# A four-layer language-model tower on one core: order of the latent projections, number format of the slot list, and shape of the router's logit products

## The edit

The latent attention's loop does rotate(b-1) after the q and v projections of b, ahead of the k projection, instead of ahead of all three; ScalarE's copies follow that order. In the routers the logits are computed as 8 expert rows by 256 tokens (gate weights loaded, rows moving), copied out by ScalarE and transposed back. The one-hot tables of the slot list are bf16; the token number is split in two values, the first mixture's weight in three, and VectorE puts them together again. In the third mixture the table of rows gets a buffer of its own, and a buffer of the decay masks is shared in exchange.

```diff
@@ -506,12 +506,12 @@
 
     LO_CHUNKS = 4
 
-    def __init__(self, nc, ctx, sh, signals, name, kind, gate, bias, attn, rows, banks, keep, in_row=None):
+    def __init__(self, nc, ctx, sh, signals, name, kind, gate, bias, attn, rows, banks, keep):
         sb = lambda n, shape, dt=F32: ctx.enter_context(nc.sbuf_tensor(f"{name}_{n}", shape, dt))
         sem = lambda n: signals(f"{name}_{n}")
         self.sh, self.kind, self.gate, self.bias, self.attn, self.rows, self.keep = sh, kind, gate, bias, attn, rows, keep
         self.NH = NH = E * CAP // P if kind == "softmax2" else ROUTED_TILES * TB
-        self.NV = NV = 2 if kind == "sigmoid" else 1
+        self.NV = NV = 5 if kind == "sigmoid" else 2
         self.gw = sb("gw", [P, DC, E])
         self.bias_row = sb("bias", [P, E])
         self.stats, self.mv, self.rstd = ([sb(f"{n}{p}", shape) for p in range(2)] for n, shape in (
@@ -526,16 +526,21 @@
         self.earlier = sb("earlier", [P, P])
         self.w2 = sb("w2", [P, K, NT])
         self.base, self.tiles, self.ends = sb("base", [P, E]), sb("tiles", [P, E]), sb("ends", [P, E])
-        self.rank, self.ebase, self.valid, self.tf, self.hi, self.lo, self.token = (
-            sb(n, [P, KT]) for n in ("rank", "ebase", "valid", "tf", "hi", "lo", "token"))
+        self.rank, self.ebase, self.valid, self.tf, self.hi, self.lo = (
+            sb(n, [P, KT]) for n in ("rank", "ebase", "valid", "tf", "hi", "lo"))
         self.tidx, self.texp = sb("tidx", [1, ROUTED_TILES]), sb("texp", [1, ROUTED_TILES])
         self.tcmp = sb("tcmp", [1, ROUTED_TILES, E])
         self.row_iota, self.tile_iota = sb("row_iota", [P, P]), sb("tile_iota", [P, NH])
-        self.in_row = sb("in_row", [P, KT, P])[:] if in_row is None else in_row
-        self.in_tile = sb("in_tile", [P, KT, NV, NH])
+        self.in_row = sb("in_row", [P, KT, P], BF16)
+        self.in_tile, self.hit = sb("in_tile", [P, KT, NV, NH], BF16), sb("hit", [P, KT, NH], BF16)
+        self.parts = sb("parts", [P, NV, KT], BF16)
+        self.left = sb("left", [P, KT]) if NV > 2 else None
         self.source = sb("source", [P, NH], I32)
-        self.slot_weight = sb("slot_weight", [P, NH]) if NV == 2 else None
-        self.turned, self.p_logit, self.p_pos, self.p_tot, self.p_slot = banks(NV, NH)
+        self.slot_weight = sb("slot_weight", [P, NH]) if NV > 2 else None
+        self.places = sb("places", [P, NV, NH])
+        self.by_expert = [sb(f"by_expert{p}", [E, S]) for p in range(2)]
+        self.by_expert_ps, self.by_expert_ready = sem("by_expert_ps"), sem("by_expert_ready")
+        self.turned, self.p_logit, self.p_by_expert, self.p_pos, self.p_tot, self.p_slot = banks(NV, NH)
         (self.w_in, self.attn_cleared, self.attn_in, self.consts, self.var, self.rst, self.xn_ready, self.xn_stored,
          self.turned_ready, self.xT_ready, self.logit_ready, self.soft, self.softed, self.oh_ready, self.cum_ready,
          self.count_ready, self.tile_ready, self.row_ready, self.slot_ready, self.source_ready, self.experts_ready) = (
...
@@ -584,8 +590,18 @@
     def tensor_logits(self, pe):
         def logits(b):
             pe.wait_ge(self.xT_ready, b + 1)
+            if b >= 1:
+                pe.wait_ge(self.by_expert_ready, b)
+            for c in range(DC):
+                last = pe.matmul(self.p_by_expert, self.gw[:, c, :], self.xT[b if self.keep else b % 2][:, c, :],
+                                 start=(c == 0), stop=(c == DC - 1))
+            last.then_inc(self.by_expert_ps, 1)
+
+        def logits_by_token(b):
+            pe.wait_ge(self.by_expert_ready, b + 1)
             for t in range(ST):
-                last = project_rows(pe, self.p_logit[:, b * ST + t, :], self.xT[b if self.keep else b % 2], self.gw, t)
+                last = pe.transpose(self.p_logit[:, b * ST + t, :], self.by_expert[b % 2][:, t * P:(t + 1) * P],
+                                    self.sh.ident[0:E, 0:E])
             last.then_inc(self.logit_ready, 1)
 
         pe.wait_ge(self.w_in, 16 * self.W_DMAS)
@@ -594,9 +610,13 @@
             if b >= 2:
                 pe.wait_ge(self.xT_ready, b - 1)
             turn(pe, self.turned[b % 2], self.xn[:, b * ST:(b + 1) * ST, :], self.sh.ident[:]).then_inc(self.turned_ready, 1)
+            if b >= 2:
+                logits_by_token(b - 2)
             if b >= 1:
                 logits(b - 1)
+        logits_by_token(B - 2)
         logits(B - 1)
+        logits_by_token(B - 1)
 
     def tensor_counts(self, pe):
         pe.wait_ge(self.oh_ready, 1)
@@ -618,10 +638,19 @@
         for b in range(B):
             a.wait_ge(self.turned_ready, b + 1)
             if not self.keep and b >= 2:
-                a.wait_ge(self.logit_ready, b - 1)
+                a.wait_ge(self.by_expert_ps, b - 1)
             a.copy(self.xT[b if self.keep else b % 2][:], self.turned[b % 2]).then_inc(self.xT_ready, 1)
             a.dma_start(self.rows.rearrange("(p t) d -> p t d", t=NT)[:, b * ST:(b + 1) * ST, :],
                         self.xn[:, b * ST:(b + 1) * ST, :]).then_inc(self.xn_stored, 16)
+            if b >= 1:
+                self.scalar_by_expert(a, b - 1)
+        self.scalar_by_expert(a, B - 1)
+
+    def scalar_by_expert(self, a, b):
+        a.wait_ge(self.by_expert_ps, b + 1)
+        if b >= 2:
+            a.wait_ge(self.logit_ready, b - 1)
+        a.copy(self.by_expert[b % 2][:], self.p_by_expert).then_inc(self.by_expert_ready, 1)
 
     def scalar_soft(self, a):
         a.wait_ge(self.soft, 1)
@@ -721,6 +750,14 @@
         sh, kind, base, tiles, ends, big, rank, tf, valid = (
             self.sh, self.kind, self.base, self.tiles, self.ends, self.big, self.rank, self.tf, self.valid)
         by_choice = lambda x: x[:].rearrange("p e k -> p k e")
+        if self.NV > 2:
+            weights = self.w2[:].rearrange("p k t -> p (k t)")
+            for i in range(3):
+                v.tensor_copy(self.parts[:, 2 + i, :], weights if i == 0 else self.left[:])
+                v.drain()
+                if i < 2:
+                    v.tensor_tensor(self.left[:], weights if i == 0 else self.left[:], self.parts[:, 2 + i, :], ALU.subtract)
+                    v.drain()
         v.wait_ge(self.count_ready, 1)
         if kind == "softmax2":
             v.tensor_tensor(big[:], self.oh[:], self.p_pos, ALU.mult)
@@ -758,14 +795,10 @@
         v.drain()
         v.scalar_tensor_tensor(self.lo[:], self.hi[:], -float(P), tf[:], ALU.mult, ALU.add)
         per_slot = [P, KT, self.NH]
-        v.tensor_tensor(self.in_tile[:, :, 0, :], bc(self.tile_iota[:], per_slot),
-                        self.hi[:].unsqueeze(2).broadcast_to(per_slot), ALU.is_equal)
+        v.tensor_tensor(self.hit[:], bc(self.tile_iota[:], per_slot), self.hi[:].unsqueeze(2).broadcast_to(per_slot), ALU.is_equal)
         v.drain()
-        if self.NV == 2:
-            v.tensor_tensor(self.in_tile[:, :, 1, :], self.in_tile[:, :, 0, :],
-                            self.w2[:].rearrange("p k t -> p (k t)").unsqueeze(2).broadcast_to(per_slot), ALU.mult)
-        v.tensor_tensor(self.in_tile[:, :, 0, :], self.in_tile[:, :, 0, :],
-                        self.token[:].unsqueeze(2).broadcast_to(per_slot), ALU.mult)
+        for i in range(self.NV):
+            v.tensor_tensor(self.in_tile[:, :, i, :], self.hit[:], self.parts[:, i, :].unsqueeze(2).broadcast_to(per_slot), ALU.mult)
         v.drain().then_inc(self.tile_ready, 1)
         per = KT // self.LO_CHUNKS
         for c in range(self.LO_CHUNKS):
@@ -789,9 +822,13 @@
 
     def vector_source(self, v):
         v.wait_ge(self.slot_ready, 1)
-        v.tensor_copy(self.source[:], self.p_slot[:, 0, :])
-        if self.NV == 2:
-            v.tensor_copy(self.slot_weight[:], self.p_slot[:, 1, :])
+        v.tensor_copy(self.places[:], self.p_slot)
+        v.drain()
+        v.scalar_tensor_tensor(self.source[:], self.places[:, 0, :], float(NT), self.places[:, 1, :], ALU.mult, ALU.add)
+        if self.NV > 2:
+            v.tensor_tensor(self.slot_weight[:], self.places[:, 2, :], self.places[:, 3, :], ALU.add)
+            v.drain()
+            v.tensor_tensor(self.slot_weight[:], self.slot_weight[:], self.places[:, 4, :], ALU.add)
         v.drain().then_inc(self.source_ready, 1)
 
 
...
...
@@ -2287,8 +2325,6 @@
                     else:
                         pe.wait_ge(v_ready, b)
                     turn(pe, p_x, xn, sh.ident[:]).then_inc(turned, 1)
-                    if b >= 1:
-                        rotate(b - 1)
                     pe.wait_ge(xT_ready, b + 1)
                     if b == 0:
                         pe.wait_ge(fold_ready, 5)
@@ -2299,7 +2335,7 @@
                         last = project_rows(pe, p_x[:, t, :], xT, Wvo, t)
                     last.then_inc(v_ps, 1)
                     if b >= 1:
-                        pe.wait_ge(krot_ready, b)
+                        rotate(b - 1)
                     project_lat(b, "k", Wkl, k_ps)
                 rotate(B - 1)
 
```

(17 more changed lines are left out.)

## The program it belongs to

```python
# second layer's attention, 16 heads, latent width 32
qkv = x @ c_attn_w.T + c_attn_b
q, k, v = heads(split(qkv))
q_lat, k_lat, v_lat = q @ q2l_w.T + q2l_b, k @ kv2l_w.T + kv2l_b, v @ kv2l_w.T + kv2l_b
q_lat = q_lat * cos + rotate_half(q_lat) * sin
k_lat = k_lat * cos + rotate_half(k_lat) * sin
att = einsum('bhql,bhkl->bhqk', q_lat @ wqk_w.T + wqk_b, k_lat) * L ** -0.5   # causal softmax, values, output follow

# routers: first mixture sigmoid, second softmax, third softmax over the two best, with capacity
scores = sigmoid(xf @ gate_w.T)
_, sel = top_k(scores + expert_bias, 2)
order = argsort(sel.reshape(-1))          # tokens sorted by expert: the slot list
routed = xf[order // 2] * score           # rows gathered for the experts
```

## Where the time went without the edit

| what | value |
|---|---|
| time, median of 3 runs | 2053.37 us (2050.55 to 2053.42) |
| the profiled execution's own time | 2052.17 us |
| its span | 2050.4 us |
| mean granted TensorE clock | 0.902 of full speed |
| TensorE matmul busy | 1644.2 us, 80% |
| VectorE busy | 1110.1 us, 54% |
| ScalarE busy | 731.1 us, 36% |
| GpSimd busy | 390.6 us, 19% |

### One profiled run, no edit

One profiled execution on the slowest core, in us unless ns is written; L12 is line 12 of the kernel. 1 busy time (PEld: TensorE's weight loads), 2 busy tenths in 40 slices (PEclk: granted clock), 3 DMA queues, 4 the chain that ended last, 5 costly groups with the idle time before them and its releaser, 6 DMA issues. The chain is left out here.

```text
span 2050.4 us, 28215 instructions
## 1 busy us (share of the span) xinstructions
PE 1644.2 (80%) x9458; PEld 1320.5 (64%) x9460; DVE 1110.1 (54%) x3105; ACT 731.1 (36%) x2036; POOL 390.6 (19%) x505
## 2 busy tenths in 40 slices
PE   1989889998688878768849899679999958888365
PEld 1777778776576555466738688567787746555233
DVE  4778744232555577651126554623333267888686
ACT  0322221111111499602213243023423126899343
POOL 3000013321630000114353200130100073101000
PEclk9999979999898899859979999579999979999788
DMA  4000021675110000117821000323321040000001
GB/s 123 1 0 0 0 88 53 187 212 142 49 31 0 1 2 2 34 60 225 244 72 47 1 1 1 147 72 88 108 93 61 20 136 21 2 2 2 1 0 41
DMA packets 72351, 121.46 MB, mean 59 GB/s; under 512 B 16800, under 2 KB 46624, under 8 KB 70176
## 3 DMA queue, kind: packets, MB, share of 16 engines
q1 hardware_dynamic: 39296, 64.25, 10.4%
q0 software_dynamic: 11712, 32.00, 5.7%
q10 hardware_dynamic: 21216, 23.60, 3.2%
HBM read 94.12 MB, written 25.69 MB: 58 GB/s over the span
## 5 line engine op out<-in xcount | busy, mean ns | idle before, releaser
L2639 PE MATMUL x_bank<-x_xT,x_wf 128*128 128x320 f32 x512 | 141.3, 437 | 1.4 <-ACT x_xT L2661 1.4
L2650 PE MATMUL x_bank<-x_wp,x_hT 128*128 128x256 f32 x640 | 140.3, 381 | 1.1 <-DVE x_hT L2702 1.1
L2650 PEld LDWEIGHTS x_bank<-x_wp,x_hT 128*128 128x128 f32 x640 | 121.1, 190 | 18.9 <-DVE x_hT L2702 3.0
L115 PE MATMUL x_bank<-x_xT,x_w 128*128 128x256 f32 x552 | 128.6, 383 | 1.4 <-ACT x_xT L985 1.4
L2000 ACT ACTIVATE a_pr<-a_pr,a_negmax 128x256 f32<-128x256 f32 x256 | 127.0, 502 | 7.2 <-POOL a_negmax L1845 4.0
L123 PE MATMUL x_bank<-x_w,x_hT 128*128 128x256 f32 x432 | 108.3, 394 | 24.3 <-ACT x_hT L1004 11.2
L2639 PEld LDWEIGHTS x_bank<-x_xT,x_wf 128*128 128x128 f32 x512 | 98.6, 193 | 42.1 <-ACT x_xT L2661 1.8
L2676 ACT ACTIVATE x_r<-x_bank 128x320 f32<-128x320 f32 x128 | 55.9, 437 | 174.8 <-PE x_bank L2639 174.8
L115 PEld LDWEIGHTS x_bank<-x_xT,x_w 128*128 128x128 f32 x552 | 105.9, 192 | 16.5 <-ACT x_xT L985 2.0
L2414 ACT ACTIVATE a_pr<-a_pr,a_negmax 128x128 f32<-128x128 f32 (+1 forms) x256 | 113.4, 449 | 5.8 <-DVEq L2507 2.3
L2702 DVE TENSOR_TENSOR x_hT<-x_r 128x320 f32<-128x320 f32 x128 | 63.0, 493 | 95.2 <-ACT x_r L2676 95.2
(11 more groups left out here) (582 smaller groups left out, 3728.6 us busy)
## 6 DMA issues: line engine op xcount, KB each, us to landing
x_w<-L_ffn_experts SPq DMA_DIRECT2D x23, 512.0 KB, 4.1
x_w<-L_ffn_experts SPq DMA_DIRECT2D x46, 256.0 KB, 3.5
slot_results<-x_y ACTq DMA_DIRECT2D x46, 256.0 KB, 4.4
x_wf<-L_ffn_c_fc SPq DMA_DIRECT2D x8, 1024.0 KB, 6.1
x_wp<-L_ffn_c_proj SPq DMA_DIRECT2D x8, 1024.0 KB, 4.8
x_w<-L_ffn_experts SPq DMA_DIRECT2D x23, 257.0 KB, 4.1
slot_results<-x_y ACTq DMA_DIRECT2D x8, 640.0 KB, 6.5
x_bo<-L_ffn_b_out SPq DMA_DIRECT2D x23, 128.0 KB, 3.6
```

Source lines behind the costliest of these rows:

```text
L115: last = pe.matmul(out, w[:, c, m0:m0 + m], xT[:, c, :], start=(c == 0), stop=(c == chunks - 1))
L2639: last = pe.matmul(p_g[n % GB], wf[p][:, c, f * P:(f + 1) * P], xT[p][:, c, half * HALF:(half + 1) * HALF], start=(c == 0), stop=(c == DC ...
L2650: last = pe.matmul(p_o[t % 2], hT[:, f, t * P:(t + 1) * P], wp[p][:, f, :], start=(f == 0), stop=(f == FC - 1))
```

## Expected

TensorE was taken to pace the latent attention's loop, slowed by idle time and a low clock. 2053.4 - 34 (loop) - 15 (slot list) + 13 (logits) = 2017, a little for the clock: 2015 us, between 2000 and 2030.

## Timing with the edit

The edit saved 2.6% of the run time.

The changed kernel takes 1998.91 us (median of 4, 1998.21 to 2002.59) beside 2052.36 us of the kernel before: a ratio of 0.9744, 95% interval 0.9727 to 0.9761. It is faster by 53.4 us. The profiled executions' spans are 1997.0 and 2050.4 us.

The account below looks back on a forecast made before the run.

Parts of the forecast that it names:

- The step that failed: the logits: Router logits: no win at the low clock; transposes and last copy cost 4.5 us for each router, 13 us.
- the lift of the clock: Router logits: the longer moving operand may raise TensorE's clock and take the loss back; only 2017 to 2015 us was credited.
- the reason given in advance: Router logits: the longer moving operand may lift TensorE's clock, which would take back the 13 us loss.
- The loop: Latent attention: q and v ahead of rotation cover the wait; period 20.45 to 15.7 us, 34 us over seven sequences.
- one period for all: Latent attention's loop: 20.45 us taken per sequence, seven of eight gaining 4.8 us each.
- The slot list: Routers' slot products in bf16: 13 us won in second and third together, about 2 us in the first.
- the first router: Slot list there: about 2 us won, less than elsewhere because shared expert work fills TensorE.
- The way to the other side: VectorE's chain still sets the loop's period and routers' logits lose 5 us each: 2065 us; slower by over 0.2%: 0.03.

## Looking back

### Why the prediction was wrong, and where it was right

**What made the kernel faster.** The main cause is the loop of the latent attention. With the loop reordered alone the kernel took 2021.0 us beside 2052.7 us, 31.7 of the 53.4 us. The slot list in bf16 alone took 12.8 us off, and the new logits alone 6.0 us. Together that is 50.5 us, and the whole change measured 53.4 us; no run says where the remaining 3 us are, and 2.4 us of difference stand in stages outside the loop and the routers. In the one trace of the new logits alone, two stages that they leave as they were took 9.2 us more than before, so the times of single changes do not add up exactly.

**The step that failed: the logits.** The prediction had them cost 4.5 us in each of three routers, 13 us in all, because it kept TensorE at half clock: four passes of 256 columns as long as eight of 8 columns, and the transposes and the last copy on top. At half clock that sum is right: the first block's four passes took 1.88 us, forecast as 1.8. But after the first two blocks the same passes took 1.03 us and the four transposes 0.66 in place of 1.1 us, and a block took 1.76 us from 844.43 to 846.19, under the 2.45 us of before. The mean granted clock of the three phases went from 0.50 to 0.92, 0.85 and 0.86, and the phases ended 1.9, 2.5 and 2.3 us sooner. So the term was +13 us and measured -6.7 us. The prediction named the lift of the clock and put 2 us on it for the whole kernel; it should have priced both levels of the clock for this phase from its own rows, and weighed them, since the difference of 20 us is half of the forecast gain.

**Why the clock rose.** TensorE was never idle for long in this phase, before or after: busy 19.1 of 19.9 us before, and yet at half clock to the phase's end. Two things are shown. First, the gain is the clock's and not that of fewer passes: in a kernel that ran both forms, eight old passes took 0.96 us and four new ones 1.03 where the clock was full. Second, the reason given in advance, that long moving operands lift the clock, is only a part of it. With the old products kept and the new ones added behind them, TensorE was busy 31.0 of 31.1 us, 1.88 us of every 4.36 with 256 columns; the clock was 0.50 for the first 27 us and 1.00 only for the last 4, and the kernel took 2071.4 us. With the old passes gone it was 1.00 from about 5 us on. So the clock rose early only in kernels without the passes that load 128 columns of weights and move 8. The Trainium skill, page "TensorE: Matmul & The Clock Gate", section "What's actually happening", says that the throttled clock is the default state and that activity of the array releases it. The traces agree in part: each rise came while TensorE worked, but TensorE's rows were 96% busy in the phase before and the clock stayed at 0.50. What of an old pass goes with the late rise, the weight load or the few columns, was not tried, so this cause stays open.

**The loop: right in its mechanism, 3 us too large.** The prediction said that putting q and v ahead of the rotation covers a wait of 2.96 us and the low clock that follows, for a period of 15.7 us in place of 20.45 and 34 us in all. The period is 15.20 us, and the loop won 30.8 us. Both halves were shown apart: with seven products that nobody reads put in the wait and the old order kept, the loop fell from 160.7 to 143.8 us, so the clock is 16.9 us and the wait 13.9 us. The times of the whole kernel agree: 17.2 us less with the added products and 31.7 us less with the new order. The prediction took one period for all. But not every sequence before took 20.45 us; the second projection came at 553.38 and the third 17.45 us later:

```profile
553.38 3.62 PE L115 MATMUL a_bank<-a_xT,a_Wql 128*128 128x256 f32 x16
...
565.57 0.67 PE L2273 MATMUL a_bank<-a_qcos,a_bd_qk 128*128 128x256 f32 x2 [2.96 <-issue]
...
570.83 3.62 PE L115 MATMUL a_bank<-a_xT,a_Wql 128*128 128x256 f32 x16
```

There the wait was 2.96 us as well, but the clock had not fallen: it was 1.00 in this rotation, and its first two instructions took 0.67 us in place of 1.19. The seven intervals before average 20.0 us. By the rows, the first sequence, which starts at half clock in both kernels (its q projection takes 6.10 and 6.04 us), won 4.2 us, the six behind it 4.5 us each, and the last rotation, which waits 4.1 us now and 3.4 us before, gave back 0.7 us.

**The slot list: right for two routers, wrong for the first.** Forecast were 13 us for the second and third router; the stretch from logits to first gather won 7.5 and 8.3 us in the changed kernel, 15.8 us. Each bf16 pass costs about 0.10 us at half clock (granted 0.50 in both kernels), where a pass of 32-bit numbers cost 0.217 us, and there are half as many; TensorE now waits for VectorE's row tables. For the first router 2 us were forecast. It lost 1.4 us with the new slot list alone: the products got 3.9 us shorter, but VectorE's tables took 10.9 us in place of 6.1 and hold back the shared expert's product by the same 4.8 us. The prediction counted TensorE's time there and left out that VectorE's added tables stand ahead of work that TensorE waits for.

**The way to the other side** that the prediction named, VectorE's chain setting the loop's period, is not there: TensorE's only wait in a steady period is 0.68 us, for ScalarE's copy.

### What to carry to other kernels

A wait on TensorE can cost more than its own length: here covering seven waits of 3 us won 14 us, since other waits of TensorE took their place in part, and the half clock after them was another 17 us, so price both when independent products can be put into a wait. Where the profile shows a phase of small products busy and at half clock, price its replacement at both levels. When tables move from one engine to another, look at what else stands in the queue of the engine that now makes them.

### What the runs showed of the hardware

- A busy TensorE can stay at half clock: busy 19.1 of 19.9 us with 8-column passes and 128-column weight loads it ran at 0.50 to the end. A mix with 256-column passes for 1.88 of every 4.36 us ran at 0.50 for 19 to 27 us and at 1.00 behind that (0.56 to 0.66 on the mean); without the old passes the same phases ran at 0.80 to 0.93.
- The same wait need not bring the same clock: behind waits of 2.96 us the rotation ran at 1.00 in one sequence (565.57) and at 0.63 in another (602.15) of the same trace.
- VectorE can be held for a whole instruction of GpSimd. A copy of 128x256 32-bit numbers took 8.15 us beside a GpSimd memset of 6.94 us, and 0.29 us in the changed kernel, where it ended 1.8 us ahead of it. The Trainium skill, page "SBUF — State Buffer", section "SBUF: two separate sides", says that GpSimd and a VectorE instruction in a two-port mode share a pair of ports as an exclusive lock, which the one that starts first holds for its whole instruction. The trace fits the lock, as the copy ended 0.15 us after the memset, but not the order of starts: the copy shows as started 1.1 us before the memset. With the new slot list alone it started 1.1 us before it too and took 0.29 us. What held the one and not the other is not shown. By where it puts one instruction, an edit elsewhere can be worth 4.5 us more or less here.
- The kernel before is itself unsteady: of 15 runs 13 took 2050.63 to 2054.29 us and two took 2040 us, these at a mean granted clock of 0.907 and 0.908 in place of 0.900 to 0.903. The changed one lies within 4.4 us in four runs. Four traces with the old order of the loop, this stage's code being the same in all, show it at 150.0, 160.7, 162.5 and 165.4 us, with periods behind the first of 17.4 to 20.5 us by whether the clock falls in the wait; three traces with the new order show 129.0 to 130.0 us. So the new order also takes this spread away. That it makes the spread of the whole kernel is likely, but was only seen in the traces.
